# A graph kernel on one core: source one-hots and first rows on ScalarE, the first table in five parts, a second pair of banks in hop 3

### What does this kernel compute?

```
xn = layernorm(x)
h = xn
for _ in range(2):                       # hops 1 and 2
    msg = segment_sum(norm[:, None] * h[src], dst)   # norm = dinv[src] * w * dinv[dst]
    h = 0.5 * msg + 0.5 * xn
x = x + relu(h) @ W.T + b + linear_attention_0(xn)
x = x + moe_0(layernorm(x))
xn = layernorm(x)
g = relu(relu((xn*(1+eps1) + segment_sum(xn[src], dst)) @ W1a + b1a) @ W1b + b1b)   # hop 3
g = relu((g*(1+eps2) + segment_sum(g[src], dst)) @ W2a + b2a) @ W2b + b2b           # hop 4
x = x + g + linear_attention_1(xn)
x = x + moe_1(layernorm(x))
```

### Which lines change?

- ScalarE instead of VectorE makes the source one-hots (`sources_of`): each is |source - iota|, and then relu(1 - that), with a wait on its own semaphore between. In hop 1 they stand in ScalarE's list between the copies of keys and values and the square roots, in hop 2 by themselves. TensorE's build waits for the cell and for the source.
- GpSimd does the two memsets of VB, ahead of its other first steps but one.
- The layer norm's statistics move to rounds 6 to 30 of the degree loop, the aggregates to rounds 31 to 39; round 40 asks ScalarE for the root, round 42 makes its reciprocal and the shift -mean/std. ScalarE then makes the 25 normalised rows during the loop.
- `table[0]` goes out in five parts of five tiles, in the order of groups 3, 0, 4, 1, 2 (VectorE scales groups 3 and 4, ScalarE 0 to 2).
- In hop 3, slabs 1 and 3 use the banks TV; each slab waits for the add of the slab that last used its banks.

```diff
--- before.py
+++ after.py
...
@@ -315,6 +316,12 @@

+        def slab_banks(b):
+            return TV if b in (1, 3) else EDGE
+
+        def slab_freed_by(b):
+            return None if b < 2 else b - 2 if b < 5 else b - 1
+
         EARLY = 9
@@ -352,7 +359,7 @@
         QUADS = -(-T // 4)
-        TABLE_DMAS = [2, GROUPS, GROUPS]
+        TABLE_DMAS = [GROUPS, GROUPS, GROUPS]

@@ -395,10 +402,9 @@

-            sp.wait_ge(table_sbuf[0], A_ROWS)
-            load(sp, rows_of_table(0, 0, A_ROWS), R[:, 0:A_ROWS, :], table_written[0])
-            sp.wait_ge(rows_scaled, T - A_ROWS)
-            load(sp, rows_of_table(0, A_ROWS, T), R[:, A_ROWS:T, :], table_written[0])
+            for done, count, g in ((rows_scaled, 1, 3), (table_sbuf[0], 1, 0), (rows_scaled, 2, 4), (table_sbuf[0], 2, 1), (table_sbuf[0], 3, 2)):
+                sp.wait_ge(done, count * GROUP)
+                load(sp, rows_of_table(0, g * GROUP, (g + 1) * GROUP), R[:, g * GROUP:(g + 1) * GROUP, :], table_written[0])
             def store_slab(b):
@@ -742,6 +748,9 @@
             nc.gpsimd.memset(X[:, T - 1, :], 0.0).then_inc(x_zeroed, 1)
+            nc.gpsimd.memset(VB[0:PARTS, :], 0.0).then_inc(sums_cleared, 1)
+            pool.wait_ge(sums_cleared, 1)
+            nc.gpsimd.memset(VB[0:1, :], 1.0).then_inc(sums_cleared, 1)
             st.add(nc.gpsimd.memset(ident[:, :], 1.0))
@@ -876,7 +885,8 @@
                 n = 2 * s + j
-                pe.wait_ge(cells_ready, 2 * n + 2)
+                pe.wait_ge(cells_ready, n + 1)
+                pe.wait_ge(sources_ready, n + 1)
                 nc.tensor.matmul(build_bank(s)[:, 0:CELLS], sources_in[:, n % CELL_RING, :], cells[:, n % CELL_RING, :],
@@ -1077,13 +1087,15 @@
                     for c in range(KC):
-                        if q == 0 and b > 0:
-                            pe.wait_ge(dense_added, KC * (b - 1) + c + 1)
+                        if q == 0 and b == 1:
+                            pe.wait_ge(pv_free, V_FFN0)
+                        if q == 0 and b > 1:
+                            pe.wait_ge(dense_added, KC * slab_freed_by(b) + c + 1)
                         f = slice(c * P, (c + 1) * P)
...
                             for part, rows16 in enumerate((hi16[:, t, f], both16[:, t, 0, f], both16[:, t, 1, f])):
-                                mm = nc.tensor.matmul(EDGE[c][:, 0:SLABW], rows16, pieces[i % 4][:, n, :],
+                                mm = nc.tensor.matmul(slab_banks(b)[c][:, 0:SLABW], rows16, pieces[i % 4][:, n, :],
                                                       start=(t == 0 and part == 0), stop=(t == T - 1 and part == 2))
@@ -1232,8 +1244,12 @@

+            root(rstd)
+            act.wait_ge(scales_ready, 1)
+            for t in range(T):
+                nc.scalar.activation(N[:, t, :], X[:, t, :], ACT.Identity, scale=rstd[:, t:t + 1],
+                                     bias=sc[:, 200 + t:201 + t]).then_inc(xn_ready, 1)
             root(dnode[:, 0:T])
-            root(rstd)
             act.wait_ge(degree_ready, 2)
@@ -1245,16 +1261,33 @@

-            for t in range(T):
+            def sources_of(subs):
+
+                for s in subs:
+                    if s == 0:
+                        act.wait_ge(sub_diag, 2)
+                    for n in (2 * s, 2 * s + 1):
+                        if n >= CELL_RING:
+                            act.wait_ge(built, n - CELL_RING + 1)
+                        hot = sources_in[:, n % CELL_RING, :]
+                        nc.scalar.activation(hot, iota500[:, 0:P], ACT.Abs, scale=-1.0, bias=source_in[:, n:n + 1]).then_inc(source_step, 1)
+                        act.wait_ge(source_step, n + 1)
+                        nc.scalar.activation(hot, hot, ACT.Relu, scale=-1.0, bias=ones[:, 0:1]).then_inc(sources_ready, 1)
+
+            for r in range(ROUNDS):
+                t, half = divmod(r, 2)
                 b = t % 2
-                if t >= 2:
-                    act.wait_ge(kv_used, t - 1)
-                for half in range(2):
+                sources_of(subs_of(1, r)[2:])
+                if t < T:
+                    if t >= 2 and half == 0:
+                        act.wait_ge(kv_used, t - 1)
                     o = A.next()
...
                     nc.scalar.activation(kvsq[:, b, part], o[:, :], ACT.Square).then_inc(pa_free, 1)
-                root(sc[:, 256 + 32 * b:256 + 32 * b + 16])
+                sources_of(subs_of(1, r + 1)[0:2])
+                if t < T and half == 1:
+                    root(sc[:, 256 + 32 * b:256 + 32 * b + 16])
             act.wait_ge(degree_ready, 3)
@@ -1273,6 +1306,8 @@
             act.sem_inc(mix_sb, 1)
+            for r in range(ROUNDS):
+                sources_of(subs_of(2, r))
             for s in range(GROUPS + 2):
@@ -1464,10 +1499,9 @@
                 st.add(nc.vector.memset(wflat, 0.0))
-                st.add(nc.vector.memset(VB[0:PARTS, :], 0.0))
                 st.add(nc.vector.tensor_copy(iota16, iota_w[:, :]))
                 st.settle()
-                st.add(nc.vector.memset(VB[0:1, :], 1.0))
+                dve.wait_ge(sums_cleared, 2)

@@ -1477,19 +1511,28 @@

+            shift = sc[:, 200:200 + T]
+
             def statistics_beside(r):

-                t = r - (ROUNDS - T)
-                if t == 0:
+                first, aggregates, ready = 6, 31, 42
+                if r == first:
                     dve.wait_ge(x_loaded, 32)
-                if t >= 0:
+                if first <= r < first + T:
+                    t = r - first
                     st.add(nc.vector.bn_stats(stats[:, t, :], X[:, t, :]))
-
-            def first_statistics():
-                st.settle()
-                for t in range(T):
-                    st.add(nc.vector.bn_aggr(mv[:, t, :], stats[:, t, :]))
-                st.settle()
+                if r == aggregates:
+                    st.settle()
+                for t in range(3 * (r - aggregates), min(3 * (r - aggregates) + 3, T)):
+                    if t >= 0:
+                        st.add(nc.vector.bn_aggr(mv[:, t, :], stats[:, t, :]))
+                if r == ready - 2:
+                    st.settle()
+                    nc.vector.tensor_scalar(rstd, mv[:, :, 1], LN_EPS, None, ALU.add).then_inc(asked, 1)
+                if r == ready:
+                    one_over_root(rstd)
+                    nc.vector.scalar_tensor_tensor(out=shift, in0=mv[:, :, 0], scalar=-1.0, in1=rstd,
+                                                   op0=ALU.mult, op1=ALU.mult).then_inc(scales_ready, 1)

@@ -1500,13 +1543,8 @@
                 nc.vector.tensor_scalar(dnode[:, 0:T], dnode[:, 0:T], 1e-12, None, ALU.max).then_inc(asked, 1)
-                nc.vector.tensor_scalar(rstd, mv[:, :, 1], LN_EPS, None, ALU.add).then_inc(asked, 1)
                 one_over_root(dnode[:, 0:T])
                 nc.vector.tensor_tensor(dnode[:, 0:T], dnode[:, 0:T], dnode[:, T:2 * T], ALU.mult).then_inc(degree_ready, 1)
-                one_over_root(rstd)
-                for t in range(T):
-                    nc.vector.tensor_scalar(N[:, t, :], X[:, t, :], mv[:, t, 0:1], rstd[:, t:t + 1],
-                                            ALU.subtract, ALU.mult).then_inc(xn_ready, 1)
                 dve.wait_ge(degree_ready, 2)
@@ -1538,7 +1576,6 @@
             degrees()
-            first_statistics()
             first_rows()
@@ -1657,8 +1694,6 @@
                     nc.vector.tensor_scalar(cells[:, n % CELL_RING, :], iota500, cell_of[:, n:n + 1], None, ALU.is_equal).then_inc(cells_ready, 1)
-                    nc.vector.tensor_scalar(sources_in[:, n % CELL_RING, :], iota500[:, 0:P], source_in[:, n:n + 1], None,
-                                            ALU.is_equal).then_inc(cells_ready, 1)

@@ -1967,7 +2002,7 @@
                         win = AT[:, c, bass.ds(base, SLABW)]
-                        nc.vector.scalar_tensor_tensor(out=win, in0=EDGE[c][:, 0:SLABW], scalar=dense_ok, in1=win,
+                        nc.vector.scalar_tensor_tensor(out=win, in0=slab_banks(b)[c][:, 0:SLABW], scalar=dense_ok, in1=win,
                                                        op0=ALU.mult, op1=ALU.add).then_inc(dense_added, 1)
```

More of the change, by code:

```diff
@@ L183, in build @@
         pass_ready = [sem(f"pass_ready{h}") for h in range(5)]
-        table_sbuf = [sem(f"table_sbuf{h}") for h in range(4)]
-        table_written = [sem(f"table_written{h}") for h in range(3)]
+        table_sbuf = {h: sem(f"table_sbuf{h}") for h in (0, 1, 3)}
+        table_written = [sem(f"table_written{h}") for h in range(2)]
         group_stored = [sem(f"group_stored{g}") for g in range(GROUPS)]
@@ L198, in build @@
         route_mm, route_sb = sem("route_mm"), sem("route_sb")
-        expert_loaded = sem("expert_loaded")
         w2_scaled, w2b_loaded = sem("w2_scaled"), sem("w2b_loaded")
@@ L206, in build @@
         cols_loaded, b2_loaded = sem("cols_loaded"), sem("b2_loaded")
-        w1_loaded, w1_used = sem("w1_loaded"), sem("w1_used")
```

(3 more changed lines are left out.)

### What does the profiler show before the change?

The page is one execution under the profiler, slowest core; times in us unless marked ns, Lnnn a source line. Parts: engine busy times, 40 slices in busy tenths (PEclk is TensorE's granted clock), DMA queues, the critical chain, the costliest instruction groups (busy, mean ns, idle before and its releaser), DMA issues.

```text
span 2971.8 us, 33705 instructions
## 1 busy us (share of the span) xinstructions
PE 2477.6 (83%) x12264; PEld 1722.4 (58%) x12264; DVE 1303.0 (44%) x3539; ACT 454.1 (15%) x963; POOL 884.5 (30%) x917
## 2 busy tenths in 40 slices
PE   4567777776766766589969998999999998999999
PEld 3455655655555555567845565565555556566665
DVE  8887867766765757433482214131000003131221
ACT  0211110111000000022331103330000010413222
POOL 0177777774777777320030000120000000000000
PEclk9989998997888879769989999999999999989999
DMA  3134344343344344210022220022111000000001
GB/s 105 57 100 135 103 138 139 105 140 109 104 140 140 104 140 125 72 49 1 18 76 71 79 77 29 32 99 65 50 51 56 29 1 21 1 11 11 11 11 44
DMA packets 77650, 211.87 MB, mean 71 GB/s; under 512 B 16445, under 2 KB 33845, under 8 KB 76073
## 3 DMA queue, kind: packets, MB, share of 16 engines
q0 software_dynamic: 40800, 111.47, 12.7%
q1 hardware_dynamic: 36681, 98.17, 10.0%
HBM read 169.10 MB, written 40.47 MB: 71 GB/s over the span
## 4 chain that ended last, share of the span: by engine, by line
PE 64%; DVE 16%; DMA 7%; issue 5%; POOL 3%; ACT 2%; DVEq 1%; SPq 0%; ACTq 0%; POOLq 0%
PE ps L1114 16%; PE ps L1150 13%; DMA rows<-table,src_i 7%; PE ps L555 7%; PE ps L1086 7%; PE ps L1208 5%; POOL rows L494 3%; PE ps L981 3%; PE ps L992 3%; DVE onehot L674 2%; DVE NN L1671 2%; DVE NN L1659 2%; PE ps L880 1%; DVE NN L1660 1%; DVE NN L1682 1%
## 5 line engine op out<-in xcount | busy, mean ns | idle before, releaser
L494 POOL DMA_INDIRECT rows<-table,src_i x832 | 812.5, 977 | 389.2 <-issue 296.6
L555 PE MATMUL ps<-onehot,rows 128*128 128x128 f32 x3328 | 551.1, 308 | 212.4 <-DMA rows<-table,src_i 178.0
L555 PEld LDWEIGHTS ps<-onehot,rows 128*128 128x128 f32 x3328 | 524.3, 220 | 319.5 <-issue 206.2
L1114 PE MATMUL ps<-AS,WA 128*128 128x400 f32 (+1 forms) x768 | 259.7, 501 | 11.5 <-ACT NN L1352 5.1
L880 PE MATMUL ps<-NN 128*128 128x500 bf16 x416 | 170.7, 410 | 114.9 <-DVE NN L1660 99.4
L674 DVE TENSOR_SCALAR onehot<-iota_w,rel,wgt 128x128 f32<-128x128 f32 x848 | 231.1, 358 | 2.8 <-DVE iota_w L714 1.6
L1114 PEld LDWEIGHTS ps<-AS,WA 128*128 128x128 f32 x768 | 148.6, 194 | 121.4 <-issue 5.8
L1114 PE MATMUL ps<-NN,WA 128*128 128x400 f32 (+1 forms) x640 | 213.3, 495 | 1.0 <-ACT rows L1365 0.7
L2086 DVE SCALAR_TENSOR_TENSOR X<-ps,WA,X 128x256 f32<-128x256 f32 x150 | 72.5, 484 | 272.0 <-PE ps L1208 272.0
L1352 ACT ACTIVATE AS<-ps,small 128x400 f32<-128x400 f32 (+1 forms) x224 | 131.2, 586 | 334.4 <-PE ps L1114 334.4
L1114 PEld LDWEIGHTS ps<-NN,WA 128*128 128x128 f32 x640 | 122.1, 191 | 89.0 <-issue 1.3
(11 more groups left out here) (353 smaller groups left out, 3055.2 us busy)
## 6 DMA issues: line engine op xcount, KB each, us to landing
adjacency<-NN SPq DMA_DIRECT2D x8, 2550.0 KB, 9.1
onehot<-adjacency SPq DMA_DIRECT2D x40, 510.0 KB, 3.5
WA<-adjacency SPq DMA_DIRECT2D x40, 510.0 KB, 3.5
rows<-table,src_i POOLq DMA_INDIRECT x832, 2.8
table<-NN SPq DMA_DIRECT2D x10, 640.0 KB, 3.3
table<-WA SPq DMA_DIRECT2D x25, 256.0 KB, 2.0
WA<-in_experts SPq DMA_DIRECT2D x6, 768.0 KB, 4.1
X<-in_x SPq DMA_DIRECT2D x1, 3072.0 KB
```

What stands on the lines that cost most here:

```text
L494: nc.gpsimd.indirect_dma_start(slot_of(h, j, k), None, table[h - 1][:, :], bass.IndirectOffsetOnAxis(index, 0)).then_inc(gathered[h - 1][( ...
L555: mm = nc.tensor.matmul(EDGE[j % 2][:, c * P:(c + 1) * P], row[:, c * P:(c + 1) * P], onehot[:, j % 2 * U + k, :], start=(k == 0 and c == ...
L1114: mm = nc.tensor.matmul(o[:, 0:n.stop - n.start], weights[:, k, c * P:(c + 1) * P], src[:, k, n], start=(k == 0), stop=(k == chunks - 1))
```

### What were the times without the change?

| | us |
|---|---|
| median of three timed runs | 2977.78 (2976.58 to 2977.94) |
| the profiled execution, its time | 2973.64 |
| the profiled execution, span from first to last instruction | 2971.8 |
| busy: TensorE, VectorE, GpSimd, ScalarE | 2477.6, 1303.0, 884.5, 454.1 |

### Faster or slower?

The kernel now needs 0.53% less time.

The changed kernel takes 2960.19 us (median, 2958.76 to 2961.96) where the kernel before takes 2977.18 (2975.01 to 2977.94): ratio 0.9947, 95% interval 0.9935 to 0.9959.

What follows compares the result with a forecast made beforehand. The prediction took GpSimd's gather issue rate, 1.25 us a gather, to bound both hops, leaving gains only ahead of the first gather: -4.6 + 2.6 - 5.3 = -7.3 us, from 2977.78 to 2970.5 us, range 2965 to 2976.5.

Steps and rivals of the forecast that it cites:

- I cost the move at nothing: the cover is the gather rate: Hop 1: source one-hots on ScalarE, 0.8 us each, six fitting a 10 us round of gathers; 0 us.
- keeps its 524.5 us: Hop 2: starts 7.3 us earlier but takes as long as before; 0 us, bounds -5.7 to 0.
- a rival at 0.08: Both hops: GpSimd gets faster because removed VectorE instructions also held up gathers; 13 us more, 2957.5; chance 0.08.
- Start: Before the degree loop: 6.2 us saved by moving memsets to GpSimd, VectorE beginning 1.6 us later; net -4.6 us.
- Loop: Degree loop: moved statistics free, added aggregates and small instructions cost 2.6 us; bounds 0 to 4.9.
- Table: Degrees to first gather: rows earlier, first part early, 12.7 us from first issue to first gather; -5.3 us.
- The ring: Hop 1: 16 buffers make early gathers wait for products; all lost, gain 2.6 us, 2975.2; chance 0.18.
- ScalarE, hop 3: ScalarE: source one-hots some 0.8 us each, covered by gathers; hop 3: second banks worth 0, between 0 and -1.3 us.
- The sum: Whole kernel: start, loop and table give -7.3 us, hops unchanged; median 2970.5 us.

Runs made afterwards that it cites:

- e3: Changed kernel, with VectorE also making an unread 16-bit 128x128 one-hot behind each cell one-hot; ratio 0.9977 to the kernel before.
- e12: Changed kernel, with VectorE also making an unread 128x128 one-hot from and to 32-bit tiles behind each cell one-hot; ratio 0.9986 to the kernel before.
- e14: Changed kernel with the source one-hots back on VectorE, in the order cell, cell, source, source; ratio 0.9966 to the kernel before.
- e15: Changed kernel, with VectorE also making an unread one-column 32-bit one-hot behind each cell one-hot; ratio 0.9985 to the kernel before.
- e8: Changed kernel with VectorE's long two-SBUF-operand instructions moved ahead of hop 1, replaced or cut into pieces; 2952.64 us, ratio 0.9924 to the kernel before.
- e4: Changed kernel with the two memsets of VB back on VectorE; ratio 0.9975 to the kernel before.
- e7: Changed kernel with the first table in two transfers of 15 and 10 tiles again; ratio 0.9958 to the kernel before.
- e6: Changed kernel with statistics, aggregates and normalised rows as before the change, table parts in order of groups 0 to 4; ratio 0.9947 to the kernel before.
- e5: Changed kernel with all hop 3 slabs in banks EDGE again, each waiting for the previous slab's add; 2961.26 us, ratio 0.9950 to the kernel before.
- e10: Changed kernel with every ScalarE activation pair for a source one-hot made twice; one run, 2964.28 us.
- e11: e8 with round 1's first-slab memset and cells before the attention's first normalisation, and VB's memsets after GpSimd's first seven steps; 2948.05 us, ratio 0.9911.

### Why was the prediction wrong?

**The step that failed** is "I cost the move at nothing: the cover is the gather rate", with hop 2 that "keeps its 524.5 us". The forecast saw that TensorE's 99.4 us of waiting were no prize, which e3 confirms, but it took GpSimd's rate as independent of the instructions that VectorE was to lose. The 5.7 us by which hop 2 stood above 518.8 were in plain sight; of these 4.5 went, and hop 1 ended 2.4 us shorter, which by itself is within the scatter of that hop. These 7.0 us are half of the profiled gain and cover the 6.6 by which the span's gain exceeds the forecast; the medians' gain exceeds it by 9.7, of which some 3 are the distance of the execution profiled before from its median. The 7.0 us were in the forecast as a rival at 0.08 (13 us, 2957.5), by another mechanism: "the removed instructions also held up the gathers". Those did so for 0.3 us of hop 2; mainly they moved the cell one-hots, and a few destination one-hots, to where these hold gathers (e12, e14, e15). That the measured 2960.19 comes within 3 us of that rival's time is thus in part luck: it wanted 13 us from the hops. The argument against that rival, that 415 steps of hop 2 lost only 5.7 us, was a size and not a reason: 5.7 us is 0.2% of the kernel.

The Trainium skill ("GPSIMD Engine Reference", Specifications) has VectorE and GpSimd contend for their shared SBUF interfaces when VectorE's instruction has two SBUF inputs or runs in a two-port mode. The first half agrees with the 4.05 us gather at 132.77 and with e8. For the second half the prediction said that hop 2 shows no such loss; it did, with one-input cell one-hots, though no row shows in which mode they ran. Both kinds hold a gather in the same way. This is VectorE's instruction beside the gather at 132.77, which ends at 132.77 + 4.05 = 136.82, that is 0.83 us after it (135.99); beside the cell one-hots it was 0.81 to 0.84:

```profile
132.50 3.49 DVE L1594 TENSOR_TENSOR AS<-NN,VB 128x3200 f32<-128x3200 f32 x1 [14.61 <-ACTq L1245]
```

**Start.** -4.6 forecast, -5.7 measured (e4). The price of the memsets was right (2.95 forecast, 2.87 and 2.86); mis-sized were the copy and its wait, 0.9 from the end of line 1466, in fact 0.1, and VectorE's delay, 1.6 against 1.3.

**Loop.** +2.6 forecast, +1.3 measured: from first one-hot to the last instruction 82.5 us (21.87 to 104.38) against 81.2 (27.46 to 108.67). So about half of the added work, as the forecast priced it, lengthens the loop.

**Table.** Right in sum and in its transfer time: -5.4 from degrees to first gather against -5.3, and 12.75 us from first issue to first gather against 12.7. The split of the credit was not made: e7 gives 4.8 us to the five parts, e6 leaves 1.3 to the early rows and the order of the parts.

**The ring.** The forecast left 0.7 us of room, and at the place where it gave way GpSimd had gained 10.4 - 3.8 = 6.6 us instead of the 4.7 assumed. The gather of round 4, place 3, stood at 184.09 and would stand at 172.48 + 1.25 = 173.73; it waited 1.34 instead of the usual 0.30. So this rival took 1.0 us back in this execution, 2.2 in e5's and nothing in e6's. Its place is not round 6, place 6, as forecast: VectorE's memset of the first slab stands ahead of round 2's cells, and it came only 3.8 us earlier (168.26 after 172.04), the gather 10.4. In e8, where GpSimd runs freer, the same place takes 6.0.

**ScalarE, hop 3.** Right: 0.75 us a pair against 0.8, the move covered (e10), the banks worth nothing (e5). The Trainium skill's rule ("ScalarE: Activation LUTs", Rules for kernel authors) that such work belongs on VectorE is right on the engine time, 330.6 us against 113.7. On the path its loss did not come: ScalarE's time is covered, and hop 2 became shorter.

**The sum.** -5.7 + 1.3 - 5.4 = -9.8 at the first gather instead of -7.3, then -7.0 in the hops instead of 0, +0.8 between the hops and +2.0 behind them, both of which differ as much between profiles of one kernel: -13.9 of the span.

### What carries over to other kernels?

When an engine's issue rate sets the pace, compare each of its steps with the undisturbed one before calling other engines' work hidden, and look at what runs beside the long steps: here nearly the whole loss above 1.25 us a gather came beside VectorE's instructions, and 1.0 us from one wait of the ring. Idle time in front of an engine that isn't the bound is no prize, but the instructions that cause it may still hold the bound in another way. And of a change in several parts, ask for each part alone: one engine's memsets, the split transfer and the moved one-hots made this gain, the second banks and the early rows little or none.

### What did the runs show of the hardware?

- A gather of 0.95 us that is held by an instruction of VectorE with two SBUF operands ends 0.81 to 0.83 us after that instruction, however long this is: 4.05 us beside the first of two products of 128x3200, and the same distance in all 44 gathers of over 1.05 us beside such instructions (512 to 3200 columns) in hop 1 of the kernels before and after. In ten pieces of 640 columns, with the other edits of e8, all the excess of the first 16 gathers of hop 1 falls from 5.7 us (changed kernel) to 2.5 (e8).
- A one-input cell one-hot of 500 columns holds a gather in the same way, 0.81 to 0.84 us from its end to the gather's, if the gather begins 0.075 to 0.2 us after it (350 of 361 in hop 2 of all profiles). The 32 late ones of the kernel before lose 0.11 us each on average. How many gathers begin in that window is changed by a one-column instruction between the cell one-hots (e15).
- VectorE's memset of 5100 columns (4.31 us) holds none: of the 199 gathers that begin beside it in hop 2 of all profiles, none is late. Beside its additions of 500 columns with one operand in PSUM, 11 of 747 are.
- It goes the other way too: a VectorE cast of 0.38 us took 1.39 beside GpSimd's memset of 3328 columns (e11).
